# Sending the maxima rows from ScalarE and weighing an item's last banks at its own end, in three attentions of an eight-core kernel

## The chip, the cores and the metric

The kernel runs on all 8 cores of one Trainium2 chip, one launch, the same program on every core with its own share of the data; the cores exchange nothing. The metric is device time in microseconds (us) of the slowest core. Before the change three runs took 1332.82 to 1337.3 us, median 1334.19.

The engines of a core are told by these names: TensorE (PE; PEld are its weight loads), VectorE (DVE), ScalarE (ACT), GpSimd (POOL) and SyncE (SP), which here only issues transfers. Each engine runs its own instructions in order and waits for the others on semaphores.

## The reference, cut to what matters

The model has four layers; each computes `x = x + s * silu(f)` from the normed `xn`, with an attention `s` and a feed-forward part `f`. The diff touches the attentions of layers 0, 1 and 3 (a0, a1, a3 below). Layer 0's, cut:

```python
def _L0_attn_ref(x, w_qkv, w_o):            # 2 batches, 1024 tokens, 16 heads of 8
    q, k, v = ...                           # projections, rotary on q and k
    allowed = (j <= i) & (j >= i - 64)
    bias = jnp.where(allowed, 0.0, -jnp.inf)
    scores = einsum('bhqd,bhkd->bhqk', q, k) * 8 ** (-0.5) + bias
    attn = softmax(scores, axis=-1)
    out = einsum('bhqk,bhkd->bhqd', attn, v)
    return out.reshape(B, S, 128) @ w_o
```

Layer 1's attention is causal over all 1024 keys, for the core's own batch. Layer 3's is not masked; it has two softmaxes per head whose results are subtracted, and a core computes only its own 256 queries.

## The kernel before, in words

Each of the three attentions is an instance of `TiledAttention` and runs the same `tiled` functions, one per engine. The work is cut into items. An item is four heads (eight half heads in a3) with all their queries: 8 items in a0 (2 batches by 4 groups of heads, called steps there), 4 in a1, 4 in a3.

An item is computed in two passes.

The first pass finds each query's maximum. TensorE computes scores into a ring of two double banks of PSUM (`ring_use`, L880), VectorE takes their maxima (`maximum`, L1827; the reductions are L1835, L1841 and L1847), and at the end TensorE turns the maxima over (L890). ScalarE writes the negated maxima's high part in bf16 (`high`, L1456, instruction L1462), VectorE the low part (`low`, L1862, instruction L1867). These two are the "maxima rows". Four small transfers (`max_rows`, L614, L623 in a0 and L627 in a1 and a3) copy them into rows of the item's Q tile, where K has rows of ones, so that the second pass's matmuls subtract the maximum by themselves.

The second pass computes the logits again, transposed, one bank at a time (`logits`, L914; the first matmul of a bank is L867 in a0, and the others are L868 to L875, in a1 and a3 L933). The first bank of an item waits for the item's rows. ScalarE turns each bank into probabilities (L1492); three PSUM banks take turns, so TensorE can be three banks ahead. Four banks (four heads) are a pack: an item of a0 has 2 packs, of a1 10, of a3 8. `weigh` (L938, matmuls L961 in a0, L970 otherwise) multiplies a pack's probabilities with V into the one bank of sums; in a1 it also waits for GpSimd's mask of the diagonal (L2409). ScalarE's `take` (L1465, instruction L1475) copies the sums out and frees that bank. V has a column of ones, so the sums hold the softmax's denominators too.

The first pass of item i+1 and the start of item i+2 run between the banks of item i (`a.sent` says after which bank). Each item's turned maxima come in the first half of the item before, so `high` of item i+1 stands on ScalarE after a given bank (`a.high_after`): in a0 after the item's fifth of eight.

The order of weighing: a pack is weighed two banks into the next pack, and the last pack of an item two banks into the next item:

```python
if (i or q) and j == a.perbank - 2:
    weigh(*divmod(i * a.packs + q - 1, a.packs))
```

SyncE's queue is written out by hand (`attention`, L579). In the loop over items it does, in this order: `max_rows(i)`, which waits for VectorE's low part; `write_back` (L643), which writes the reciprocals of an earlier step's denominators to DRAM; `gather` (L636), which collects the denominators of step i-2 and waits for its last `take`; `fill` (L596, instruction L610), which loads a coming step's Q and K into the slot of a finished one and waits for that step's last weighing; at item 2 of a0 the weights of the next layer (`fetch`, L576); and `spread_out` (L649, instruction L654), which reads the reciprocals back, copied over 32 partitions. The spread of step s waits until the multiply of step s-1 is done.

That multiply (`even`, L732, instruction L738) runs on GpSimd in a0 and a3 and on VectorE in a1. VectorE makes the reciprocals (`inverted`, L1811, instruction L1816) between its maxima: in a0 step s's after the last maximum of item s+3. The attention's end (`post`, L993) multiplies the last step directly and runs the output projection (L1006), which needs the multiplies of all steps.

Of the kernel before, what the change touches and what calls it, by code (L numbers as in the profile page):

```python
# [242 lines left out]
def build(nc, w, out):  # L243
    with ExitStack() as ctx:
# [111 lines left out]
        c = Carver()  # L356
# [3 lines left out]
        c = Carver(c.at)  # L360
# [14 lines left out]
        for l in range(DEPTH):  # L375
            c = Carver()
# [9 lines left out]
        c = Carver(BF.work_at)  # L386
# [6 lines left out]
        c = Carver(a1_weights)  # L393
# [5 lines left out]
        c = Carver(3 * TOK)  # L399
# [11 lines left out]
        c = Carver(ARENA - F1_WEIGHTS)  # L411
# [3 lines left out]
        c = Carver()  # L415
# [156 lines left out]
        def _(sp):  # L572
# [6 lines left out]
            def attention(a, e, B, meanwhile=()):  # L579
# [31 lines left out]
                              .then_inc(e["kq"][s % a.slots].sem, 16)  # L611


                def max_rows(i):  # L614
                    s, qbs = a.items[i]
                    sp.wait_ge(*e["maxed"](a.turned(i)))
                    t = slice(qbs[0] * a.block, (qbs[-1] + 1) * a.block)
                    step, n = a.max_row(1) - a.max_row(0), a.tall * a.tiles
                    for k, part in enumerate((B.hi, B.lo)):
                        row = a.max_row(0) + k  # L620
                        if a.window:
                            for r in range(a.tiles):
                                sp.dma_start(B.Q[row + r * step:row + r * step + 1, s % a.slots, :, t], part[r * n:(r + 1) * n, i % 2, :]) \  # L623
                                  .then_inc(e["rows"].sem, 16)
                            continue
                        for c in range(a.chunks):
                            sp.dma_start(B.Q[row:row + (a.tiles - 1) * step + 1:step, s % a.slots, c, t], part[c * n:(c + 1) * n, i % 2, :]) \  # L627
                              .then_inc(e["rows"].sem, 16)

                spill(0, 0, 1)  # L630
                sp.wait_ge(*e["parts"](16 * 6))
                sp.wait_ge(*e["zeroed"](1 + a.window))
# [30 lines left out]
                if a.batches == 1:  # L663
                    fill(2)
                for i in range(len(a.items)):
                    max_rows(i)
                    if i == 0 and a.batches > 1:
                        fill(2)
                        spill(1, 0, 4)
                        fill(3)  # L670
# [76 lines left out]
        def _(pe):  # L747
# [85 lines left out]
            def tiled(a, e, B, between=None, sums_free=None, beside=None):  # L833
# [146 lines left out]
                for i in range(len(a.items)):  # L980
                    for n in range(a.total):
                        q, j = divmod(n, a.perbank)
                        logits(i, q, j)
                        for use in a.sent.get(i * a.total + n, ()):
                            ring_use(*use)
                        if i * a.total + n in similar_at:
                            beside(similar_at[i * a.total + n])
                        if (i or q) and j == a.perbank - 2:
                            weigh(*divmod(i * a.packs + q - 1, a.packs))
                weigh(len(a.items) - 1, a.packs - 1)  # L990


            def post(a, e, B, wo):  # L993
# [372 lines left out]
        def _(act):  # L1366
# [72 lines left out]
            def tiled(a, e, B, after_values=None, after_maxima=None, first_lists=None, softened=None):  # L1439
# [13 lines left out]
                    after_values()  # L1453


                def high(i):  # L1456
                    r = a.order[i, a.ring - 1]
                    n = a.tall * a.heads
# [16 lines left out]
                    act.activation(B.o[:, half, g, t], bank[a.sum_banks[f % len(a.sum_banks)]][:, 0:a.block], ACT.Copy).then_inc(e["taken"].sem, 1)  # L1475

                high(0)
                if after_maxima:
                    after_maxima()
                if a.batches == 1:  # L1480
                    act.wait_ge(*e["parts"](16 * 6 * 2))
                for i in range(len(a.items)):
                    quads = a.quads[a.items[i][1]]
                    for q in range(a.packs):
                        cols = BL if a.window else sum(x[2] - x[1] for x in quads[q][2])
                        quad = i * a.packs + q
                        for j in range(a.perbank):
# [5 lines left out]
                               .then_inc(e["probs"].sem, 1)  # L1493
                            if n in a.high_after:
                                high(a.high_after[n])
                            if n - 1 in similar_at:
                                first_lists(similar_at[n - 1])
                            if n in soft:
                                softened(soft[n])
                            if j == a.perbank - 1 and quad:  # L1500
                                last = divmod(quad - 1, a.packs)
                                if a.quads[a.items[last[0]][1]][last[1]][4]:
                                    take(*last)
                take(len(a.items) - 1, a.packs - 1)


            def post(a, e, B, bias=None):
# [1069 lines left out]
```

## Time and profile before

The profiled execution took 1331.88 us; its slowest core, number 6, has a span of 1330.2 us from first to last instruction (the other cores 1318.7 to 1328.6). The page of core 6:

| engine | busy us | share of the span | share of the chain that ended last |
|---|---|---|---|
| TensorE, matmul | 978.9 | 74% | 43% |
| VectorE | 758.5 | 57% | 20% |
| ScalarE | 578.5 | 43% | 7% |
| GpSimd | 240.3 | 18% | 1% |
| SyncE's queue | issues only | | 14% |
| DMA | | 21.4% of 16 engines | 9% |

The busy share is an average over stages. The chain is followed back from the last instruction, at each step to what released it. An idle time in a timeline stands in brackets at the instruction that ended it, with what released it. The granted clock is TensorE's, as a part of 2.4 GHz; 0.50 is 1.2 GHz.

By the windows of the trace a0 (58 to 245 us) keeps TensorE busy for 122.16 of 187 us, a1 (812 to 965) for 130.27 of 153, a3 (1187 to 1327) for 116.65 of 140.

### The profile page before, as it was taken

How to read it: one execution, taken by the hardware profiler on the slowest of the kernel's cores; microseconds unless marked ns; L12 is line 12 of the kernel's file. 1: busy time of each engine (PE TensorE's matmuls, PEld its weight loads, DVE VectorE, ACT ScalarE, POOL GpSimd, SP SyncE). 2: the span in 40 equal slices, each digit the busy share in tenths (PEclk: the TensorE clock that was granted, in tenths of full speed). 3: DMA queues.
4: the chain of work that ended last, by engine and by line, in shares of the span. 5: the costliest groups of instructions: out<-in, count | busy, mean ns of one | idle time of the engine just before them, and what ended most of it. 6: DMA issues, size and time to landing. Idle time of an engine off the chain costs nothing.

```text
span 1330.2 us, 23351 instructions; the slowest of 8 cores (1318.7 to 1330.2 us)
## 1 busy us (share of the span) xinstructions
PE 978.9 (74%) x9198; PEld 525.0 (39%) x9198; DVE 758.5 (57%) x1509; ACT 578.5 (43%) x1384; POOL 240.3 (18%) x254
## 2 busy tenths in 40 slices
PE   5565775876967897787687667997895447596996
PEld 2333442335435333543533244332245334272343
DVE  2732221575674458557644655876669991456751
ACT  3323332356455335645633412675540002343685
POOL 2100011550540027036002001223200004000001
PEclk9768778888988898898898775999885557796998
DMA  3566311151151005205240070100000004120000
GB/s 99 136 153 162 67 56 51 30 123 37 40 123 49 0 29 120 65 18 121 50 154 0 1 168 0 25 3 25 27 1 2 1 1 142 27 81 1 17 11 21
DMA packets 45597, 74.37 MB, mean 56 GB/s; under 512 B 13743, under 2 KB 18008, under 8 KB 44720
## 3 DMA queue, kind: packets, MB, share of 16 engines
q1 hardware_dynamic: 45488, 72.88, 21.4%
q8 instruction: 73, 1.20, 0.4%
q14 instruction: 36, 0.29, 0.1%
HBM read 36.06 MB, written 11.72 MB: 36 GB/s over the span
## 4 chain that ended last, share of the span: by engine, by line
PE 43%; DVE 20%; SPq 14%; DMA 9%; ACT 7%; issue 6%; POOL 1%; PEld 0%; PEldq 0%; ACTq 0%; DVEq 0%
SPq L709 9%; DMA arena<-arena 5%; PE psum L970 4%; PE psum L933 4%; DMA arena<-dens 3%; PE psum L900 3%; DVE m_part L1847 3%; DVE arena L1994 2%; PE psum L1107 2%; PE psum L790 2%; PE psum L805 2%; PE psum L1123 2%; PE psum L1125 2%; PE psum L1131 2%; PE psum L773 2%
## 5 line engine op out<-in xcount | busy, mean ns | idle before, releaser
L1492 ACT ACTIVATE arena<-psum 128x512 f32<-128x512 f32 (+1 forms) x352 | 187.7, 582 | 165.8 <-PE psum L875 89.6
L1847 DVE TENSOR_REDUCE m_part<-psum 128x2 f32<-128x1024 f32 (+1 forms) x128 | 146.8, 1185 | 43.3 <-PE psum L900 30.1
L2434 POOL TENSOR_TENSOR arena<-arena 128x512 f32<-128x512 f32 x64 | 108.0, 1703 | 257.6 <-DVE arena L1994 257.2
L933 PE MATMUL psum<-arena 128*128 128x256 bf16 (+2 forms) x448 | 95.7, 313 | 18.5 <-ACT arena L1492 8.5
L1428 ACT ACTIVATE arena<-psum,arena 128x128 f32<-128x128 f32 x256 | 91.2, 430 | 27.0 <-DVE arena L1800 27.0
L1994 DVE SCALAR_TENSOR_TENSOR arena<-psum,arena 128x512 f32<-128x512 f32 x128 | 86.9, 744 | 14.2 <-ACT arena L1576 11.6
L773 PE MATMUL psum<-arena 64*64 64x128 f32 x1024 | 47.7, 339 | 53.7 <-DMA arena<-arena 30.3
L970 PE MATMUL psum<-arena 128*32 128x256 f32 (+3 forms) x896 | 76.7, 448 | 4.5 <-POOL arena L2409 3.6
L738 POOL TENSOR_TENSOR arena<-arena 128x1024 f32<-128x1024 f32 (+1 forms) x13 | 20.7, 1601 | 326.5 <-DMA arena<-dens 326.5
L1797 DVE TENSOR_REDUCE arena<-psum 128x8 f32<-128x1024 f32 x32 | 39.2, 1224 | 64.3 <-PE psum L777 63.8
L900 PE MATMUL psum<-arena 24*128 24x512 bf16 (+4 forms) x320 | 59.1, 386 | 13.6 <-DVE m_part L1847 6.1
L2409 POOL TENSOR_SCALAR_AFFINE_SELECT arena<-arena 128x128 f32<-128x128 f32 x128 | 36.4, 309 | 176.7 <-ACT arena L1492 176.6
L933 PEld LDWEIGHTS psum<-arena 128*128 128x128 bf16 x448 | 33.5, 99 | 86.8 <-ACT arena L1492 48.2
L1428 ACT ACTIVATION_READ_ACCUMULATOR arena<-psum,arena 128x1 f32 x256 | 67.5, 270 | 0.0
L1094 PE MATMUL psum<-hT,arena 128*128 128x512 f32 x128 | 60.5, 595 | 6.6 <-DVE hT L1942 5.0
L773 PEld LDWEIGHTS psum<-arena 64*64 64x64 f32 x1024 | 37.8, 170 | 64.6 <-issue 35.0
L1253 PE MATMUL psum<-arena 128*128 128x16 bf16 x1536 | 41.2, 172 | 28.6 <-issue 27.8
L1835 DVE TENSOR_REDUCE m_all<-psum 128x8 f32<-128x1024 f32 x32 | 38.8, 1218 | 37.5 <-PE psum L856 25.1
L1576 ACT ACTIVATE arena<-psum 128x1024 f32<-128x1024 f32 x32 | 32.8, 1024 | 51.9 <-PE psum L1094 51.9
L1253 PEld LDWEIGHTS psum<-arena 128*128 128x128 bf16 x1536 | 40.8, 101 | 31.9 <-issue 31.8
L1976 DVE SCALAR_TENSOR_TENSOR arena<-arena 128x1024 f32<-128x1024 f32 x32 | 49.4, 1545 | 4.6 <-POOL arena L2434 4.6
L790 PE MATMUL psum<-w_ident,arena 128*128 128x128 f32 x256 | 39.3, 304 | 13.2 <-DVE arena L1784 8.7
(284 smaller groups left out, 1886.0 us busy)
## 6 DMA issues: line engine op xcount, KB each, us to landing
arena<-arena SPq DMA_DIRECT2D x256, 64.0 KB, 2.0
arena<-parts SPq DMA_DIRECT2D x48, 192.0 KB, 8.2
arena<-arena SPq DMA_DIRECT2D x60, 128.0 KB, 2.4
arena<-dens SPq DMA_DIRECT2D x10, 512.0 KB
arena<-in_f_w SPq DMA_DIRECT2D x2, 2048.0 KB
parts<-arena SPq DMA_DIRECT2D x5, 576.0 KB, 4.2
arena<-in_f_tab SPq DMA_DIRECT2D x1, 2048.0 KB
parts<-arena SPq DMA_DIRECT2D x10, 192.0 KB, 4.0
```

The lines of the kernel that those rows point to most:

```text
L709: sp.dma_start((BF.Q, BF.K)[x][row:row + 32, 2 * four + h // 2, blk(n)], staged[32 * h:32 * h + 32, i % 4, half, :]) \
L773: pe.matmul(dst[HALF * h:HALF * h + HALF, r * BL + g * P:r * BL + (g + 1) * P].rearrange("p (k x) -> p k x", k=2), BF.Q[rows, g, u * P + H ...
L790: mm = pe.transpose(bank[4 + r][:, g * P:(g + 1) * P], BF.P[:, u % 4, r, g, :], R["ident"][:, :])
L900: mm = pe.matmul(dst[:, at:at + x1 - x0], B.Q[a.key_rows(h, False), slot, c, qt * P:(qt + 1) * P], keys_of(h, False, slot, c, slice(x0, x1 ...
L933: mm = pe.matmul(dst[:, at:at + q1 - q0], keys_of(r, True, slot, c, slice(kt * P, (kt + 1) * P)), B.Q[a.key_rows(r, True), slot, c, base + ...
L970: mm = pe.matmul(dst[r, q0:q1], B.V[:, b, g, kt, r], p, start=first and k == 0, stop=last and k == len(segs) - 1, skip_group_check=True)
L1253: mm = pe.matmul(bank[2 * v + q][:, at_s * 2 * KEY_LOW:(at_s + 1) * 2 * KEY_LOW], onea[:, v, t, :, e], onew[:, x, v, t, :, e], start=(x == ...
L1428: act.activation(BF.P[:, u % 4, r, g, :], score_ring[u % 2][:, r * BL + g * P:r * BL + (g + 1) * P], ACT.Exp, bias=BF.low[:, u, r, g:g + 1 ...
L1492: act.activation(B.PT[:, n % 8, 0:cols], bank[a.logit_banks[n % len(a.logit_banks)]][:, 0:cols], ACT.Exp, scale=a.scale) \
L1847: dve.tensor_reduce(row[:, h0:h1 + 1:h1 - h0], score_ring[r % 2].rearrange("p (r x) -> p r x", r=2)[:, :, 0:x1 - x0], AX_X, ALU.max).then_ ...
L1994: dve.scalar_tensor_tensor(out=into, in0=bank[2 * (i % 2) + half], scalar=V[:, 2 * x + half:2 * x + half + 1], in1=table, op0=ALU.mult, op ...
L2434: pool.tensor_tensor(by_cos[:, i % 2, half], by_cos[:, i % 2, half], by_sin[:, i % 2, half], op).then_inc(e["sum"].sem, 1)
```

## The change

`max_rows` moves from SyncE's program to ScalarE's, with the same four transfers per item. ScalarE sends the first item's rows right after `high(0)` and those of a later item one bank after that item's `high`; it waits for VectorE's low part first. SyncE keeps one wait for item 0's low part in a0, ahead of the fill that follows it. The last pack of an item is weighed at the end of that item's own banks instead of two banks into the next item, and its `take` follows there.

```diff
@@ SyncE: attention, loop over the items @@
                 for i in range(len(a.items)):
-                    max_rows(i)
                     if i == 0 and a.batches > 1:
+                        sp.wait_ge(*e["maxed"](a.turned(0)))
                         fill(2)
                         spill(1, 0, 4)
                         fill(3)
@@ TensorE: tiled @@
                         if i * a.total + n in similar_at:
                             beside(similar_at[i * a.total + n])
-                        if (i or q) and j == a.perbank - 2:
-                            weigh(*divmod(i * a.packs + q - 1, a.packs))
-                weigh(len(a.items) - 1, a.packs - 1)
+                        if q >= 1 and j == a.perbank - 2:
+                            weigh(i, q - 1)
+                    weigh(i, a.packs - 1)
@@ ScalarE: tiled @@
+                def max_rows(i):
+                    s, qbs = a.items[i]
+                    act.wait_ge(*e["maxed"](a.turned(i)))
...
+                        if a.window:
+                            for r in range(a.tiles):
+                                act.dma_start(B.Q[row + r * step:row + r * step + 1, s % a.slots, :, t], part[r * n:(r + 1) * n, i % 2, :]) \
+                                  .then_inc(e["rows"].sem, 16)
+                            continue
+                        for c in range(a.chunks):
+                            act.dma_start(B.Q[row:row + (a.tiles - 1) * step + 1:step, s % a.slots, c, t], part[c * n:(c + 1) * n, i % 2, :]) \
+                              .then_inc(e["rows"].sem, 16)
...
                 high(0)
+                max_rows(0)
...
                             if n in a.high_after:
                                 high(a.high_after[n])
+                            if n - 1 in a.high_after:
+                                max_rows(a.high_after[n - 1])
...
-                            if j == a.perbank - 1 and quad:
-                                last = divmod(quad - 1, a.packs)
-                                if a.quads[a.items[last[0]][1]][last[1]][4]:
-                                    take(*last)
-                take(len(a.items) - 1, a.packs - 1)
+                            if j == a.perbank - 1 and q >= 1 and quads[q - 1][4]:
+                                take(i, q - 1)
+                    take(i, a.packs - 1)
```

## Rows read from the trace of the kernel before

**Rows 1.** Chain that ended last, 50 to 260 us: start us, length us, what.
```profile
124.60 10.34 DMA arena<-arena
...
189.95 8.32 DMA arena<-dens
...
235.34 9.22 PE psum L1006 x16
```

**Rows 2.** Waits, whole span: us in total, times, longest us.
```profile
PE psum L867 <- DMA arena<-arena: 41.5, 8, 14.2
```

**Rows 3.** Timeline of PE: start us, us, engine line op, operands [idle before <-releaser].
```profile
94.99 0.29 PE L867 MATMUL psum<-w_masks,w_identb 128*128 128x128 bf16 x1 [4.96 <-DMA arena<-arena]
...
99.58 1.91 PE L961 MATMUL psum<-arena 128*16 128x64 f32 x64
...
106.26 1.09 PE L961 MATMUL psum<-arena 128*16 128x64 f32 x64
...
110.38 0.23 PE L867 MATMUL psum<-w_masks,w_identb 128*128 128x128 bf16 x1 [1.60 <-DMA arena<-arena]
...
134.99 0.29 PE L867 MATMUL psum<-w_masks,w_identb 128*128 128x128 bf16 x1 [14.24 <-DMA arena<-arena]
```

**Rows 4.** Timeline of SP's queue in a0, columns as in rows 3.
```profile
114.17 3.17 SPq L610 DMA_DIRECT2D arena<-parts  x4
117.38 0.43 SPq L576 DMA_DIRECT2D arena<-in_f_qk  x1
...
122.09 3.10 SPq L623 DMA_DIRECT2D arena<-arena  x4
...
142.97 0.57 SPq L654 DMA_DIRECT2D arena<-dens  x1
...
161.16 1.73 SPq L610 DMA_DIRECT2D arena<-parts  x4
163.01 0.57 SPq L654 DMA_DIRECT2D arena<-dens  x1
```

**Rows 5.** Timeline of POOL in a0, its multiplies.
```profile
154.00 2.35 POOL L738 TENSOR_TENSOR arena<-arena 128x1024 f32<-128x1024 f32 x1 [84.97 <-DMA arena<-dens]
174.66 2.34 POOL L738 TENSOR_TENSOR arena<-arena 128x1024 f32<-128x1024 f32 x1 [18.31 <-DMA arena<-dens]
185.94 2.36 POOL L738 TENSOR_TENSOR arena<-arena 128x1024 f32<-128x1024 f32 x1 [8.94 <-DMA arena<-dens]
```

**Rows 6.** A window: start:end, us, busy us by engine, PEclk, DMA share, GB/s.
```profile
96.00:100.00 4.00, 4.00 (x64) 2.51 (x63) 1.23 (x1) 1.50 (x3) 0.00 (x0) 0.50 0.00 0
```

**Rows 7.** Timeline of ACT in a0.
```profile
92.35 0.60 ACT L1475 ACTIVATE arena<-psum 128x512 f32<-128x512 f32 x1 [2.44 <-DMA parts<-arena]
...
108.06 0.60 ACT L1492 ACTIVATE arena<-psum 128x512 f32<-128x512 f32 x1 [1.85 <-PE psum L875]
```

**Rows 8.** Timeline of DVE in a0, the reciprocal of step 1.
```profile
135.21 0.55 DVE L1816 RECIPROCAL arena<-arena 64x64 f32<-64x64 f32 x1 [13.19 <-DMA dens<-arena]
```

**Rows 9.** The page's costliest groups: busy us, mean ns | idle before, releaser.
```profile
L1835 DVE TENSOR_REDUCE m_all<-psum 128x8 f32<-128x1024 f32 x32 | 38.8, 1218 | 37.5 <-PE psum L856 25.1
```

**Rows 10.** Instructions of L623 and L627: duration ns min/median/max, first and last start.
```profile
L623 SPq DMA_DIRECT2D arena<-arena x32: 508/589/1661, 69.7 to 195.1; - x32
...
L627 SPq DMA_DIRECT2D arena<-arena x32: 495/520/607, 817.8 to 1286.2; - x32
```

**Rows 11.** Timeline of PE, the last weighing of a1 and of a3.
```profile
950.26 0.64 PE L970 MATMUL psum<-arena 128*32 128x256 f32 x8 [0.99 <-POOL arena L2409]
...
1311.67 1.07 PE L970 MATMUL psum<-arena 128*32 128x256 f32 x16 [0.69 <-ACT arena L1492]
```

**Rows 12.** Timelines of DVE and of SP's queue in a1.
```profile
894.18 0.53 DVE L1816 RECIPROCAL arena<-arena 64x64 f32<-64x64 f32 x1
...
909.73 0.51 SPq L646 DMA_DIRECT2D dens<-arena  x1
...
919.15 3.02 DVE L738 TENSOR_TENSOR arena<-arena 128x1024 f32<-128x1024 f32 x1 [3.39 <-DMA arena<-dens]
```

More of the change, by code:

```diff
@@ L611, in fill @@
                               .then_inc(e["kq"][s % a.slots].sem, 16)
[L614 to L628, printed above, removed]
                 spill(0, 0, 1)
@@ L1453, in tiled @@
                     after_values()
+                def max_rows(i):
+                    s, qbs = a.items[i]
+                    act.wait_ge(*e["maxed"](a.turned(i)))
+                    t = slice(qbs[0] * a.block, (qbs[-1] + 1) * a.block)
+                    step, n = a.max_row(1) - a.max_row(0), a.tall * a.tiles
+                    for k, part in enumerate((B.hi, B.lo)):
+                        row = a.max_row(0) + k
+                        if a.window:
[6 more added lines that the diff above has]
+                              .then_inc(e["rows"].sem, 16)
                 def high(i):
```

## The prediction

> **What bounds the kernel now.** I read the page first: TensorE is busy 74% of the span, but its chain of waits holds 14% of SyncE's queue, 9% of DMA and 20% of VectorE, so no engine is the bound over the whole. The diff touches three stretches only, the attentions a0 (58 to 245 us), a1 (812 to 965) and a3 (1187 to 1327), so I opened the chain there. In a0 the chain shows two regimes. Up to item 5 it runs through the maxima rows, 10.34 us of a transfer before item 3. From 189.95 on it runs through "spread" transfers of reciprocals (8.32 us the first), GpSimd's multiply behind each, and ends at 235.34 in a0's output projection [rows 1]. The list of waits says the same of TensorE: the first matmul of an item's logits (L867) idled 41.5 us on transfers, 8 times, 14.2 the longest [rows 2]. In TensorE's timeline these are the idles in brackets: 4.96 before item 1, 1.60 before item 2, 14.24 before item 3 [rows 3]. SyncE's timeline shows why: item 3's four rows leave at 122.09, behind the next layer's weights (L576, from 117.38), and land only when those have drained [rows 3, 4].
>
> So a0 has a chain of its own behind TensorE: SyncE spreads step 0 at 142.97, GpSimd starts on it at 154.00, and the next spread waits for GpSimd [rows 4, 5]. The end of a0 is the start of that chain plus seven rounds; what TensorE gains counts only so far as it moves that start.
>
> **The change part by part.** The sum is made against the profiled execution: 1331.88 us, span 1330.2; the median of the runs is 2.3 above it.
>
> *Weighing at the own item's end, a0.* The weighing takes 1.91 us in item 1, while the granted clock is 0.50 (1.2 GHz), and 1.09 once it has risen [rows 3, 6]. It leaves the next item, where it stood on TensorE's path, and fills the wait for the rows. At items 0/1: ScalarE's copy of the first sums waits for a spill and ends at 92.35 + 0.60 = 92.95 [rows 7]; the one bank of sums is free then, so the weighing ends at 92.95 + 1.91 = 94.9, when item 1 began anyhow (94.99). Item 1 ran from there to 110.38 - 1.60 = 108.78 [rows 3]; without the 1.91 it ends at 106.8. Its second weighing waits for the last exponential and a copy (0.5, from the copy's 0.60 and what overlaps) and ends at 106.8 + 0.5 + 1.09 = 108.4.
>
> *SyncE.* Step 5's fill waits for that weighing: 108.4 instead of 114.17, so the weights behind it leave 5.8 us earlier, at 111.6 [rows 4]. VectorE's reciprocal of step 1, whose denominators are queued behind the weights, then comes at 135.21 - 5.8 = 129.4 instead of 135.21 [rows 8]. Step 0's denominators are written back just ahead of these, so spread 0 can leave at 129.7. Before, it left at 142.97, because the fill ahead of it in program order waited for a weighing inside the delayed item 3; that weighing now comes near 120, so this cover is gone and the weights are what is late.
>
> *The rounds.* Spread 0 to GpSimd's start is 11.0, its multiply 2.35 [rows 4, 5]: 129.7 + 13.4 = 143.1. Spread 1 also waits in program order for step 7's fill, hence for item 3's second weighing. VectorE holds item 3 until its reciprocal is done: 129.4 + 0.55 + one maximum, 1.22, gives 131.2 [rows 8, 9]; then about 3.5 of 8 banks at half clock, (108.78 - 94.99) x 3.5/8 = 6.0 [rows 3], with waits for the held exponentials some 3 more, and the weighing 1.91: 142.2. The fill is issued in 1.85 (161.16 to 163.01 [rows 4]): spread 1 leaves at 144.1. From there the old gaps: to spread 2, 174.66 + 2.34 - 163.01 = 14.0; to spread 3, 185.94 + 2.36 - 177.0 = 11.3; from spread 3 to the projection, 235.34 - 189.95 = 45.4 [rows 1, 4, 5]. End: 144.1 + 70.7 = 214.8, so a0 gives 20.5. Bounds: 5.8, if only the weights' shift came through, and 21.5, if the fill did not gate spread 1. I take 20, near the walk.
>
> *Rows sent by ScalarE.* No transfer of ScalarE stands in this trace. From SyncE an issue takes 0.589 us in a0 and 0.520 in a1 and a3 [rows 10]; four per item, 16 items. Bounds for the time they hold ScalarE: 0 (beside its idle time) and 1.661 each, SyncE's slowest row. I take SyncE's medians, 2.4 and 2.1 us per item. Behind them on ScalarE stand the next exponential, the copy of sums and, through the three logit banks, TensorE. ScalarE also waits there for VectorE's low part, a short operation that the exponential ahead of it covers. In a0 the 2.4 us lie in ScalarE's idle time (1.85 in item 1, right where they fall [rows 7]) and under the chain of spreads: nothing. In a1 and a3 TensorE can be three banks ahead, three exponentials of 0.60 or 1.8 us [rows 7], so 0.3 an item remains; the first item's lie where TensorE waits for the rows anyhow. Three items each: 0.9 and 0.9.
>
> *Weighing at the end, a1 and a3.* Here the rows are not late, so TensorE now drains: it waits for the last exponential, in a1 for GpSimd's mask too. The end of each attention shows the price: 0.99 and 0.69 idle [rows 11]. Three boundaries each: 3.0 and 2.1. Bounds: 0 (where ring work hides it) and 1.7 (the weighing beside it uncovered as well).
>
> *Step 0's write-back in a1.* Its reciprocal is ready at 894.7, but SyncE stood in the rows' wait of item 3 and wrote it at 909.73; VectorE then idled 3.39 for that spread [rows 12]. This idle goes, and a1's end hangs on VectorE; but VectorE itself comes later by the 3.9 us of drains and issues. a1: -3.4 + 3.9 = +0.5, bounds -3.4 and +8. a3 has no such stall on its path: +3.0, bounds 0 and +9.
>
> **Sum.** -20 + 0.5 + 3.0 = -16.5; 1331.88 - 16.5 = 1315.4, as a median 1318.
>
> **The rivals.**
> 1. *The rows still land behind SyncE's transfers.* For it: before item 3 the transfers ran at once for all engines, and four small rows waited 10 us [rows 1]. Against: the wait was behind one queue. Then item 3 begins when the weights drain, 129.4, not near 120, and its second weighing comes at 129.4 + 13.8 = 143.2 plus 1.85: spread 1 leaves at 145.1, one later. The chain of spreads hides the rest: 1319. By the Trainium skill (DMA: Bandwidth & Descriptors, "Issuing engines are not separate DMA queues") another issuing engine saves only issue time, since the same 16 engines do the work; by that rule this rival holds. The same page ("Queues, rings and completion order") has each DMA engine take turns between queues packet by packet, which speaks for the forecast. No row here has a second queue of this size.
> 2. *Spread 0 leaves early and lands late.* It now stands behind the tail of the weights and a fill that could not start before them. For it: a spread with a fill just ahead took 11.0 and 11.65 us to GpSimd, one without 8.32 [rows 1, 4, 5]. Against: its denominators come back only once they have drained. If the 10.34 us that item 3's rows waited come on top, spread 1 leaves ten later than the 143.1, at 153.5, and a0 gives 10 to 11: 1328.
> 3. *The rounds close up.* No gate at spread 1 (21.5), later rounds 11.3 instead of 12 (3 more), a1 keeps its 3.4, and ring work hides a3's drains: -24.5 - 3.4 + 0.9 = -27, 1307 as a median.
> 4. *Slower: ScalarE's issues hold the exponentials.* Place: the six later items of a1 and a3, 24 issues. With drains (5.1) and a0's 20, they decide from (20 - 5.1)/24 = 0.62 us exposed each, that is, above SyncE's own median with nothing hidden. At 1 us: -20 + 5.1 + 24 = +9, 1343. For it: SyncE's 1.661 row; against: that one was in a0, with its queue full.
>
> **Chances.** Forecast 0.46, rival 1 0.16, rival 2 0.18, rival 3 0.12, rival 4 0.08. The range goes from 1307 (rival 3) to 1330 (rival 2 with a few us of exposed issues); it leaves rival 4 and a tail below outside. The likeliest case's own range is 1312 to 1324. A measurement of this kernel tells 0.3% (4 us) from no change: faster is below 1330.2, 0.86; same 0.06 (the slow end of rival 2); slower 0.08.
>
> **What would show each step.** Right: L867's idle of 41.5 us falls below 20 and none is near 14; a weighing stands between an item's last logits and the next L867; the weights leave near 112, spread 0 near 130, spread 1 near 144, the projection's second half near 215; ScalarE's issues take 0.5 to 0.6 us; VectorE's reciprocal of step 1 still idles, near 129; a1 and a3 together are 2 to 6 us longer. Wrong: spread 0 not before 138; issues of 1 us and more on ScalarE with TensorE idle behind them; a1 or a3 longer by over 8 us each.

## The result, and the profile after

The kernel became about 1.5% faster. Four runs of the changed kernel took 1310.07 to 1324.61 us, median 1313.1; four of the kernel before, beside them, 1332.82 to 1365.94, median 1335.74. The ratio is 0.9852, 95% interval 0.9812 to 0.9892. The prediction was 1318 with a range of 1307 to 1330. The profiled execution of the changed kernel took 1315.65 us, 16.2 below that of before; its slowest core is core 2, where before it was core 6.

The page of the changed kernel, core 2: span, busy time of TensorE (share of the span, instructions), ScalarE's new DMA queue, and the shares in the chain that ended last.

```profile
span 1313.9 us, 23339 instructions; the slowest of 8 cores (1293.7 to 1313.9 us)
PE 981.2 (75%) x9186; PEld 524.4 (40%) x9198; DVE 757.2 (58%) x1509; ACT 578.3 (44%) x1384; POOL 239.4 (18%) x254
...
q10 hardware_dynamic: 1504, 0.23, 0.1%
...
PE 46%; DVE 18%; SPq 14%; ACT 8%; issue 6%; DMA 5%; ACTq 2%; POOL 1%; PEld 0%; PEldq 0%; DVEq 0%
```

TensorE does the same work. Transfers fell from 9% of the chain to 5%, VectorE from 20% to 18%, and a new entry stands there: ACTq, 2%, most of it ScalarE's issuing of the rows. The two pages are of different cores, so these shares show a direction only.

For a0 I read core 6 in both kernels: its first high part comes at 69.26 us (69.09 before), so the times can be laid side by side. SyncE's timeline on core 6 of the changed kernel (columns as in [rows 4]; L576 is the first of the weights, L630 the write-back, L638 the spreads):

```profile
105.64 2.08 SPq L610 DMA_DIRECT2D arena<-parts  x4
107.76 0.43 SPq L576 DMA_DIRECT2D arena<-in_f_qk  x1
...
112.33 0.63 SPq L630 DMA_DIRECT2D dens<-arena  x1
113.00 0.64 SPq L624 DMA_DIRECT2D arena<-arena  x1
119.78 2.38 SPq L610 DMA_DIRECT2D arena<-parts  x4
128.19 0.55 SPq L638 DMA_DIRECT2D arena<-dens  x1
...
140.37 2.87 SPq L610 DMA_DIRECT2D arena<-parts  x4
143.34 0.54 SPq L638 DMA_DIRECT2D arena<-dens  x1
157.01 0.54 SPq L638 DMA_DIRECT2D arena<-dens  x1
167.86 0.53 SPq L638 DMA_DIRECT2D arena<-dens  x1
...
202.83 0.53 SPq L638 DMA_DIRECT2D arena<-dens  x1
```

The weights leave at 107.76 instead of 117.38, the first spread at 128.19 instead of 142.97, the second at 143.34 instead of 163.01 [rows 4]. Every later round keeps that lead. On the same core, VectorE's reciprocal of step 1 and three lines of TensorE: item 0's and item 3's first matmul of logits, and the second half of the output projection (L990, before L1006).

```profile
128.27 0.54 DVE L1818 RECIPROCAL arena<-arena 64x64 f32<-64x64 f32 x1 [9.22 <-DMA dens<-arena]
```

```profile
76.61 0.26 PE L851 MATMUL psum<-w_masks,w_identb 128*128 128x128 bf16 x1 [7.39 <-DMA arena<-arena]
...
123.55 0.29 PE L851 MATMUL psum<-w_masks,w_identb 128*128 128x128 bf16 x1 [3.82 <-DMA arena<-arena]
...
212.76 8.58 PE L990 MATMUL psum<-arena 128*128 128x512 f32 x16 [13.69 <-POOL arena L722]
```

The first of these lines is item 0: its rows came later than before, 7.39 us of idle time instead of 4.44, on every core (7.2 to 7.9, before 4.4). SyncE now sends the fill (step 2's Q and K) at the same moment as ScalarE sends the rows, 69.86; before, it sent the fill behind them, at 72.28. In a3, where no fill is sent then, the first item is not later (its first copy of sums comes 29.1 us after its high part in both kernels, core 2). TensorE still waits for item 3's rows, but 3.8 us instead of 14.24 [rows 3], and the second half of the projection starts at 212.76 instead of 235.34 [rows 1]. It waits for GpSimd's last multiply in both kernels: the chain of spreads still ends a0, only earlier.

To see where the gain lies I take the length of each attention on every core, from ScalarE's first high part to its last copy of the projected result (both in ScalarE's timeline), and the median over the 8 cores of the profiled execution. The table holds all kernels of this study; each ratio is to runs of the kernel before on the same chip.

| kernel | a0 | a1 | a3 | median us | ratio, 95% interval |
|---|---|---|---|---|---|
| before | 172.2 | 148.3 | 118.2 | 1335.74 | |
| changed | 148.6 | 144.7 | 124.4 | 1313.1 | 0.9852 [0.9812, 0.9892] |
| changed, run again | 151.9 | 146.0 | 124.1 | 1317.47 | 0.9849 [0.9800, 0.9898] |
| rows by ScalarE alone | 155.5 | 145.1 | 120.8 | 1324.8 | 0.9892 [0.9834, 0.9950] |
| weighing at own end alone | 159.0 | 150.6 | 121.1 | 1332.39 | 0.9914 [0.9863, 0.9965] |
| changed, weights by ScalarE | 145.8 | 153.1 | 125.0 | 1322.34 | 0.9842 [0.9764, 0.9920] |
| changed, weights late | 144.7 | 146.0 | 124.1 | 1320.19 | 0.9843 [0.9770, 0.9915] |
| changed, weights early | 149.4 | 146.7 | 124.4 | 1320.27 | 0.9893 [0.9829, 0.9957] |
| changed, weights last | 139.7 | 153.8 | 124.4 | 1311.25 | 0.9795 [0.9758, 0.9832] |
| weights early, a1 and a3 cut back | 148.4 | 144.3 | 120.7 | 1314.74 | 0.9839 [0.9797, 0.9880] |
| weights last, a1 and a3 cut back | 138.4 | 145.4 | 117.7 | 1308.3 | 0.9782 [0.9735, 0.9829] |

The medians are over all runs, while the ratios leave executions with a disturbed die out; the kernel before had medians of 1335.74 to 1342.23 in these batches. So ratios are compared, and the stage lengths are the sharper measure: a3 repeats within 0.3 us between two runs of the changed kernel, a0 within 3.3. The changed kernel's balance is a0 -23.6, a1 -3.5, a3 +6.2.

### The profile page after: what moved, and what is told of

Same layout as the page of the kernel before. It is cut to its first block, busy times and chain, and to the rows that moved or that the text cites. A ratio compares the mean times of both kernels' runs of the same rounds, so it can differ in the third digit from the quotient of the medians.

```text
span 1313.9 us, 23339 instructions; the slowest of 8 cores (1293.7 to 1313.9 us)
## 1 busy us (share of the span) xinstructions
PE 981.2 (75%) x9186; PEld 524.4 (40%) x9198; DVE 757.2 (58%) x1509; ACT 578.3 (44%) x1384; POOL 239.4 (18%) x254
## 4 chain that ended last, share of the span: by engine, by line
PE 46%; DVE 18%; SPq 14%; ACT 8%; issue 6%; DMA 5%; ACTq 2%; POOL 1%; PEld 0%; PEldq 0%; DVEq 0%
SPq L693 10%; PE psum L954 5%; PE psum L917 4%; DVE m_part L1849 3%; PE psum L884 3%; DVE arena L1996 2%; PE psum L1091 2%; DMA arena<-arena 2%; PE psum L774 2%; ACT arena L1494 2%; PE psum L789 2%; PE psum L1107 2%; PE psum L1115 2%; PE psum L1109 2%; PE psum L757 2%
## 5 line engine op out<-in xcount | busy, mean ns | idle before, releaser
L917 PE MATMUL psum<-arena 128*128 128x256 bf16 (+3 forms) x436 | 92.5, 308 | 13.3 <-issue 6.8
L1996 DVE SCALAR_TENSOR_TENSOR arena<-psum,arena 128x512 f32<-128x512 f32 x128 | 86.9, 744 | 15.8 <-ACT arena L1578 13.1
L757 PEld LDWEIGHTS psum<-arena 64*64 64x64 f32 x1024 | 37.7, 170 | 65.3 <-issue 35.4
L774 PE MATMUL psum<-w_ident,arena 128*128 128x128 f32 x256 | 38.8, 302 | 13.5 <-DVE arena L1786 8.9
```

What stands on the lines that cost most here:

```text
L757: pe.matmul(dst[HALF * h:HALF * h + HALF, r * BL + g * P:r * BL + (g + 1) * P].rearrange("p (k x) -> p k x", k=2), BF.Q[rows, g, u * P + H ...
L774: mm = pe.transpose(bank[4 + r][:, g * P:(g + 1) * P], BF.P[:, u % 4, r, g, :], R["ident"][:, :])
L917: mm = pe.matmul(dst[:, at:at + q1 - q0], keys_of(r, True, slot, c, slice(kt * P, (kt + 1) * P)), B.Q[a.key_rows(r, True), slot, c, base + ...
L1996: dve.scalar_tensor_tensor(out=into, in0=bank[2 * (i % 2) + half], scalar=V[:, 2 * x + half:2 * x + half + 1], in1=table, op0=ALU.mult, op ...
```

## The experiments

My theory: a0 is a chain of spreads, and what decides is when the next layer's weights leave SyncE's queue and drain. The rival: the late rows were themselves the cost. The edits are shown against the changed kernel, cut, and where the kernels choose by a switch, written out.

**The two halves alone.** First the rows by ScalarE in all three attentions, with the weighing left in the next item:

```diff
-                        if q >= 1 and j == a.perbank - 2:
-                            weigh(i, q - 1)
-                    weigh(i, a.packs - 1)
+                        if (i or q) and j == a.perbank - 2:
+                            weigh(*divmod(i * a.packs + q - 1, a.packs))
+                weigh(len(a.items) - 1, a.packs - 1)
```

(and ScalarE's copies of sums back to their old places). 

> The change's first half alone: ScalarE sends the maxima rows in all three attentions; the weighing stands in the next item, as before. Theory A (the chain of spreads decides a0, and what counts is when the next layer's weights leave SyncE's queue): the weights leave only about 1 us earlier than before (they still wait for a weighing inside item 2), so spread 0 leaves near 134 to 138 and spread 1 near 150; a0 gives 13 to 16 of the changed kernel's 23.5 us. Theory B (the late rows themselves were the cost): the rows land at once here too, so a0 gives 20 or more. In a1 SyncE no longer stands in a wait for rows, so step 0's denominators are written back near 895 instead of 910 and a1 is 2 to 4 us shorter under both. a3 shows the price of the issues alone: by the prediction +0.9; if the issues are what makes the changed kernel's a3 6.2 us longer, +4 or more.

Then the weighing at the item's own end, with SyncE sending the rows as before:

```diff
-                high(0)
-                max_rows(0)
+                high(0)
...
                 for i in range(len(a.items)):
+                    max_rows(i)
```

> The change's second half alone: the weighing of an item's last four banks stands at the item's own end in all three attentions; SyncE sends the rows, as before. Theory A: the weights leave SyncE's queue near 107 to 112, as in the changed kernel, so spread 0 leaves near 130 and a0 gives 15 to 19, although item 3's rows still stand behind the weights and TensorE still waits over 10 us for them. Theory B (late rows are the cost): the wait before item 3 stays, so a0 gives less than 8. In a1 the late write-back stays and the drains come on top: +2 to +4. a3 shows the price of the drains alone: by the prediction +2.1; if the drains are what makes the changed kernel's a3 6.2 us longer, +4 or more.

a0 gave 16.7 us with the rows alone and 13.2 with the weighing alone: 29.9 added up, against 23.6 for both. They share part of the gain, and the first spread shows which part. Medians over the cores, us after the first high part: it leaves at 73.3 before, at 61.1 with the rows alone, at 60.7 with the weighing alone, at 56.5 with both. Either half alone takes the weights out early enough (47.7 before, 43.4, 41.7, and 37.7 with both), and the first spread follows them by 17.7 to 19.0 in the last three kernels. The second spread, which waits for a fill behind item 3's weighing, needs both: 93.0, 78.6, 80.1, 73.6.

The rival loses against the second kernel: there item 3's rows still stand behind the weights, TensorE still waits 8.1 to 10.8 us for them (11.2 to 14.2 before; the line is of core 5), and a0 is 13 us shorter all the same. That alone does not decide, for the waits at the other items fell too. But TensorE's idle time on rows over all of a0 is 22.7 to 27.3 us with the rows alone and 13.5 to 19.8 with the weighing alone (36.7 to 42.8 before), and the kernel that waits less has the longer a0: 159.0 against 155.5. So the wait for rows does not by itself set a0's length; what is left of it in the changed kernel still costs something, as shown further down.

```profile
129.00 0.29 PE L872 MATMUL psum<-w_masks,w_identb 128*128 128x128 bf16 x1 [10.79 <-DMA arena<-arena]
```

My own numbers missed. I had let the weights leave only 1 us earlier with the rows alone; it was 4.3, because the rows also bring items 1 and 2 forward, and a0 gave 16.7, above my 13 to 16. The weighing alone was to give 15 to 19 and gave 13.2, below it.

In a3 the halves nearly add: +2.6 for the issues, +3.0 for the drains (TensorE waiting at an item's end for the last exponential), +6.2 together (5.6 added up). ScalarE's timeline on core 2 of the first kernel shows the issues' price at the last item's boundary:

```profile
1262.07 0.25 ACT L1485 ACTIVATE arena<-psum 16x128 bf16<-16x128 f32 x1
1262.65 0.60 ACT L1517 ACTIVATE arena<-psum 128x512 f32<-128x512 f32 x1 [0.33 <-PE psum L938]
1262.67 2.27 ACTq L1475 DMA_DIRECT2D arena<-arena  x4
1264.98 0.38 ACT L1498 ACTIVATE arena<-psum 128x256 f32<-128x256 f32 x1 [1.74 <-issue]
1265.26 3.75 ACT L1517 ACTIVATE arena<-psum 128x512 f32<-128x512 f32 x7
```

and the same place before, core 2:

```profile
1280.31 0.25 ACT L1462 ACTIVATE arena<-psum 16x128 bf16<-16x128 f32 x1
1280.88 0.60 ACT L1492 ACTIVATE arena<-psum 128x512 f32<-128x512 f32 x1 [0.32 <-PE psum L933]
1281.38 0.38 ACT L1475 ACTIVATE arena<-psum 128x256 f32<-128x256 f32 x1
1281.64 3.76 ACT L1492 ACTIVATE arena<-psum 128x512 f32<-128x512 f32 x7
```

From the high part to the copy of sums it takes 2.91 us with the issues and 1.07 without. Four transfers hold ScalarE for 2.27, and the copy behind them, which TensorE's next weighing waits for, comes 1.84 late. Followed from copy to copy on core 2, the three boundaries cost 0.46, 0.48 and 1.84: at the first two the exponentials catch up, at the third they don't. The drains, followed the same way on core 2 of the second kernel, cost 0.7, 0.8 and 1.1.

a1 gave 3.2 with the rows alone and lost 2.3 with the weighing alone. On core 2, from copy to copy up to item 3's first copy, the issues add 1.9 (0.3, 0.6, 0.6 and 0.3), then 5.7 is gained at once. Most of this is the stall of [rows 12], which the write-back that SyncE no longer holds takes away: before, on core 2, VectorE idled 4.14 for the spread and its multiply took 2.26; with the rows alone it did not wait and the multiply took 1.21.

**The weights in another queue.** If the weights decide, where they stand should be worth something. In the changed kernel ScalarE sends them behind item 1's copy of sums:

```diff
                     take(i, a.packs - 1)
+                    if a.name == "a0" and i == 1:
+                        for g in ("f00_first", "f00", "f0_tables"):
+                            for name in groups[g]:
+                                act.dma_start(R[name], w[name]).then_inc(load_done[g].sem, 16)
```

> The changed kernel, with the nine transfers of the next layer's weights sent by ScalarE behind item 1's copy of sums (near 105) instead of by SyncE at item 2. Theory A in the form 'one queue is worked off in order': step 0's write-back and step 1's denominators no longer stand behind the weights, VectorE's reciprocal of step 1 comes near 118, spread 0 leaves near 118 to 120 instead of 128.2, and a0 ends 6 to 10 us earlier: 1304 to 1308. Rival (the weights fill the same DMA engines whatever queue they are in, so the small transfers behind them still wait): the reciprocal stays near 127 to 130 and a0 within 2 us of the changed kernel, 1313.

a0 was 2.9 shorter than in the changed kernel's first run, within what that kernel repeats to, and the first spread left no earlier (57.6 against 56.5; I had expected it 8 to 10 earlier by the theory). By itself that doesn't decide, for a new wait came in: ScalarE issued nine transfers while its exponentials waited, and TensorE behind them (core 4, ScalarE and then TensorE):

```profile
109.69 1.57 ACT L1514 ACTIVATE arena<-psum 128x512 f32<-128x512 f32 x3 [4.40 <-issue]
```

```profile
110.35 0.29 PE L869 MATMUL psum<-w_masks,w_identb 128*128 128x128 bf16 x1 [3.06 <-ACT arena L1514]
```

What tells more is how long step 0's write-back took. The list of DMA issues in that stretch (KB each, us from issue to landing): in the changed kernel, core 2, where the weights stand ahead of it in its own queue;

```profile
dens<-arena SPq DMA_DIRECT2D x1, 16.0 KB, 15.6
```

with the weights in ScalarE's queue, core 4;

```profile
dens<-arena SPq DMA_DIRECT2D x1, 16.0 KB, 9.9
```

and with no weights near it (the next kernel, core 4).

```profile
dens<-arena SPq DMA_DIRECT2D x1, 16.0 KB, 5.0
```

A fill of four 192 KB transfers stands ahead of it in all three. Core 2 is a long case: over the eight cores the medians are 13.0 (11.3 to 15.8), 9.8 (9.2 to 10.7) and 5.0 (4.4 to 5.3). So transfers that only run beside the write-back cost it about 5 us (5.0 to 9.8), and standing behind them in one queue costs more. How much more these numbers give only roughly, because the write-back left 4.6 to 5.9 us after the first weight in the first kernel and 1.8 to 3.2 us after it in the second. The same holds of item 3's rows: 8.1 to 10.8 us of idle time from SyncE's queue behind the weights, 0.8 to 5.6 from ScalarE's queue beside them, none where there are no weights. An issuer that nothing on the chain waits for was not tried.

The Trainium skill (DMA: Bandwidth & Descriptors, "Issuing engines are not separate DMA queues") says that transfers of all issuing engines run on the same 16 DMA engines and mix there, and that a second issuer saves issue time alone. These runs agree with the first part (5.0 to 9.8 us with the weights in another queue). They differ from the second, for the small transfers also landed sooner (13.0 to 9.8 us). That fits "Queues, rings and completion order" on the same page, by which each DMA engine takes turns between the queues that have work for it; the turns themselves no trace here shows.

**The weights late.** In the changed kernel, SyncE's own queue, but behind a0's last spread:

```diff
-                    if i == 2:
-                        for group in meanwhile:
-                            fetch(group)
...
                         write_back(s)
                         spread_out(s)
+                for group in meanwhile:
+                    fetch(group)
```

> The changed kernel, with the next layer's weights still in SyncE's queue but behind a0's last spread (near 200) instead of at item 2. If the weights' 15 us of transfers are what sets the start of the chain of spreads, by either way (queue or DMA engines): spread 0 leaves near 118 to 120, spread 1 near 132 to 135, a0 ends 6 to 10 us earlier; the weights land about 215, near the next layer's start, which may take back some us: 1304 to 1310. If spread 0 is held by something else (the low part of item 3 on VectorE, the weighing), it stays near 126 to 128 and the time is 1313 or more.

The weights did set the start of the chain: the first spread left at 49.7 after the first high part (56.5 in the changed kernel), the last at 117.8 (128.3). But a0 was only 3.9 shorter, where I had expected 6 to 10. The chain that ended a0 shows where 6.9 us went, core 4 (start, us, what):

```profile
187.31 14.91 DMA arena<-dens
202.23 0.07 issue
202.29 2.35 POOL arena L742
204.64 0.04 issue
204.69 9.67 PE psum L1011 x16
```

and the same of the changed kernel, core 2:

```profile
201.25 8.03 DMA arena<-dens
209.29 0.07 issue
209.35 2.35 POOL arena L722
211.70 0.04 issue
211.75 9.27 PE psum L990 x16
```

The spread was issued ahead of the weights in the same queue, and still took 14.91 instead of 8.03 with them behind it. The place in the queue did not protect it. Over the eight cores the time from this spread's issue to GpSimd's start is 11.3 to 15.4, median 12.6, against 7.5 to 9.5, median 8.0, so the usual loss is 4.6 and core 4's is among the largest.

**The weights early.** One item earlier, behind item 1's gathering:

```diff
-                    if i == 2:
+                    if i == 1:
                         for group in meanwhile:
                             fetch(group)
```

> The changed kernel, with the next layer's weights still in SyncE's queue but one item earlier: behind item 1's gathering of denominators (about 27 us after the first high part, instead of 37.7), ahead of step 5's fill, which SyncE holds back until item 1's last weighing anyhow. The fourth run took a0's first spread 6.8 us and its last 10.5 us earlier when the weights were moved behind them, but the last spread then took 14.9 us beside the weights instead of 8.0. If the weights' transfers delay whatever runs beside them, in their queue or not, here they run beside only the small rows of item 2: spread 0 comes 5 to 7 us earlier (near 50 after the first high part), the last spread 8 to 10 earlier, it keeps its 8 us, and a0 is 7 to 10 us shorter: near 140, about 1304. Rival: item 2's rows and the fill of step 5 are late instead, by the same amount; a0 stays within 3 us of the changed kernel's 148.6.

The rival held: a0 149.4, no gain. The first spread came later (61.0), for now item 2's rows ran beside the weights: TensorE idled 2.0 to 7.1 us for them, where it had not waited in the changed kernel. The first spread stands behind a fill that waits for item 2's last weighing, and that ended at 127.66 on core 4, where the line is from:

```profile
110.57 0.29 PE L872 MATMUL psum<-w_masks,w_identb 128*128 128x128 bf16 x1 [7.10 <-DMA arena<-arena]
```

**The weights once the last spread has landed.**

```diff
                         spread_out(s)
+                if meanwhile:
+                    sp.wait_ge(*po["back"](16 * a.halves * (a.steps - 1)))
+                for group in meanwhile:
+                    fetch(group)
```

> As the fourth run, but SyncE waits until a0's last spread has landed before it sends the weights. If the 6.9 us that the last spread lost in the fourth run came from sharing the DMA engines with the weights, it takes 8 us again here and a0 ends 10 us earlier than in the changed kernel (near 138 to 139); the weights then land some 15 us after the spread, 3 to 5 us after a0's end, and the next layer's first matmuls wait for them: 1306 to 1309. If the last spread stays near 15 us, something else held it.

The last spread took 7.6 again (from its issue at 187.11 on core 4 to the weights' issue at 194.74, which waits for it), and over the eight cores 7.5 to 9.8 from its issue to GpSimd's start. a0 fell to 139.7, 8.9 below the changed kernel. The next layer's first matmul now waits for the weights, 2.82 us, where it waited 2.37 for its own input in the changed kernel:

```profile
208.83 3.64 PE L1101 MATMUL psum<-hT,arena 128*128 128x512 f32 x4 [2.82 <-DMA arena<-in_f_near]
```

So it was the weights' transfers beside it that had held the last spread, and the weights fit into the gap behind the chain almost for nothing. The median was 1311.25, not the 1306 to 1309 expected; by the ratio, taken from the first result's 1335.74, it is 1308.4, inside. In the profiled execution, 1314.51, a1 took 153 to 159 on six of the cores. The windows of a1, core 4 and then core 6 (PE busy, granted clock, DMA share, GB/s):

```profile
780.00:930.00 150.00, 132.09 (x823) 0.85 0.07 18
```

```profile
780.00:930.00 150.00, 128.48 (x838) 0.98 0.07 18
```

Core 6, at 0.98, took 144.0; core 4, at 0.85, took 154.5, with the same program. The two levels, 1.2 and 2.4 GHz, are mixed in these means. Why the clock is granted so differently to cores with the same work stays open; the kernels with the weights sent by ScalarE and with the weights early, and the next two, show an a1 of over 153 on two to four cores each.

**Putting the parts together.** First with the weights at item 1, and the change kept only where it paid: both halves in a0, the rows alone in a1, a3 as before.

```diff
-ACT_ROWS = ('a0', 'a1', 'a3')
-OWN_END = ('a0', 'a1', 'a3')
+ACT_ROWS = ('a0', 'a1')
+OWN_END = ('a0',)
```

> The fifth run's place for the weights; both halves of the change in a0; in a1 ScalarE sends the rows and the weighing stands as before; a3 wholly as before. By the stage lengths so far the change cost a3 6.2 us (2.6 for the issues, 3.0 for the drains) and gave a1 3.5, of which the rows alone gave 3.2. So a3 goes back to 118.2, a1 stays near 145, and the time is the fifth run's less 6: 1298 if a0 gives 9, 1307 if a0 stays. Rival: a3's 6.2 us are not of its own code but of when the cores reach it; then a3 stays near 124.

a3 came back to 120.7 (117.7 on two cores), a1 stayed at 144.3, a0 at 148.4: 1314.74. The 2.9 us between the two values of a3 are not of its code, which is that of the kernel before (117.8 to 118.4). Of these 2.3 are there by the second copy of sums, which starts 44.4 us after the first high part on core 0 and 42.1 on core 2; the copies behind it come 2.3 later too, and the rest is added behind the last copy. From 20 to 30 us after the first high part TensorE was granted 0.50 on core 0 and 0.93 on core 2. In the kernel with the rows alone a3's 120.7 came about otherwise, at the boundaries shown above; core 2 began there like the kernel before. So stage lengths can be compared only where the granted clock is alike. Then with the weights sent last, beside the changed kernel run again:

> The sixth run's place for the weights (sent once a0's last spread has landed), both halves of the change in a0, in a1 only the rows by ScalarE, a3 wholly as before. The two gains lie in different stages and should add: a0 near 139.7 as in the sixth run, a3 back at 118 to 120.7 as in the seventh, a1 near 145 where the clock is granted as in the changed kernel. That is 9 us and 4 to 6 us less than the changed kernel: 1298 to 1303. If the gains don't add (a later stage waits for all cores, or the weights for the slowest core), the time is that of the sixth run, 1307 to 1311.

> The changed kernel itself, run beside the eighth: 1313 by its first four runs, a0 148.6, a1 144.7, a3 124.4 by the medians over the cores; it shows how far these stage lengths repeat (a3 within 0.5, a0 within 3; a1 follows the granted clock and may stand 8 to 10 us apart between cores).

By the medians the gains add in the stages: a0 138.4, a1 145.4, a3 117.7, against 151.9, 146.0 and 124.1 of the changed kernel on the same chip. The median is 1308.3 against 1317.47, the ratios 0.9782 and 0.9849. The intervals overlap (0.9735 to 0.9829 and 0.9800 to 0.9898), so the gain over the changed kernel is shown by the stages and likely, not settled, in the whole time; its size is less than I expected (1298 to 1303). In the profiled run the slowest core had the longer a1 again (157.2).

## Why the prediction came out as it did

**In a0 the chain of spreads was the one I had, its sum 2 to 4 us small, by errors that partly cancel.** On core 6, predicted and measured: weights 111.6 and 107.76; reciprocal of step 1 129.4 and 128.27; spread 0 129.7 and 128.19; spread 1 144.1 and 143.34; spread 2 158.1 and 157.01; spread 3 169.4 and 167.86; projection's second half 214.8 and 212.76. So a0's -20 was 22.6 on this core and 23.6 by the medians.

The mis-sized term is the weights' 5.8, which was 9.6. I had item 1 run at half clock as before [rows 6]. The windows of TensorE over the same ten microseconds, before and after, core 6 (busy, granted clock, DMA share, GB/s):

```profile
94.00:104.00 10.00, 9.01 (x153) 0.55 0.10 26
```

```profile
94.00:104.00 10.00, 9.53 (x220) 1.00 0.44 85
```

The idle time of 4.96 ahead of item 1 [rows 3] had cost itself and then a stretch mostly at 1.2 GHz. On the eight cores this stretch was granted 0.52 to 0.77 before and 1.00 after. With the rows there in time TensorE stayed busy, at 2.4 GHz, and item 1's last weighing began at 104.50 and took 1.09: it ended at 105.6, where I had 108.4. I had moved the idle time out of the walk and left its clock in. That is 2.8 of the 3.8 us; the other 1.1 is the fill ahead of the weights, issued in 2.1 us instead of 3.2. Of the 3.8 us won here only 1.5 reached the first spread, since the weights then needed longer to drain (20.4 from issue to spread, 18.1 in my walk).

**Rows that land at once: the step that failed in a0.** I had none of item 3's wait left and let VectorE's reciprocal hold item 3 instead; rival 1 had all of the wait, and had the chain of spreads hide it but for 1 us. Measured were 3.82 us of 14.24 on core 6 and 0.8 to 5.6 on the eight cores, and it is not hidden. The chain that ended last, core 6 of the changed kernel, on the way to the second spread (start, us, what):

```profile
114.27 9.23 DMA arena<-arena
123.50 0.05 issue
123.55 0.29 PE psum L851
...
139.23 1.12 PE psum L945 x64
140.35 0.02 issue
140.37 0.31 SPq L610
...
143.34 11.18 DMA arena<-dens
```

Item 3 began when its rows had landed and ran on at half clock (0.50 from 124 to 134 us). Its second weighing let the fill go at 140.37, and the second spread stood behind the fill. GpSimd's first multiply was over 4.05 us before that spread (3.6 to 6.7 on the eight cores), so the spread waited for the fill alone. The chain goes through item 3's rows on seven of the eight cores, and on the same seven TensorE did not wait for VectorE in item 3. So my 144.1 for the second spread, 143.34 measured, is near partly by luck. Where the weights were late and item 3 did not wait, the second spread followed the first by 12.5 us, against 17.1 in the changed kernel (medians).

In all L851 idled 13.9 us on transfers (core 6; 9.6 to 14.7 on the eight), where L867 had idled 41.5 [rows 2] and I had asked for less than 20. Half of it is item 0's wait, which grew by 3 us: I had priced the first item's issues at nothing and did not see that the fill would run beside its rows. What that cost the chain was not tested.

**Rival 2** (the first spread leaves early and lands late) did not come: GpSimd's multiply began 9.1 after it on core 2 (137.28 - 128.21). But its mechanism is real, and the weights-late kernel met it at the last spread, with 6.9 us. **Rival 3**: the rounds did close up a little: from spread 3 to the projection 44.9 instead of 45.4, from spread 1 to spread 3 24.5 instead of 25.3.

**ScalarE's issues: mostly hidden in a0, exposed more than said elsewhere.** In a0 I had nothing for them; on the chain that ended last they hold 3.0 to 9.0 us of a0 on the eight cores, where SyncE's issues of the rows held 13.6 before (core 6). The time of one was right: median 611 ns in a0 and 542 in a1 and a3 on core 2, longest 1330 and 1098. The step that failed here is "three exponentials ahead, so 0.3 an item remains". a3's three later items paid 0.46, 0.48 and 1.84, in all 2.8 against 0.9 (both on core 2, with the rows alone); a1's paid 0.6, 0.6 and 0.3, and 0.3 came ahead of them, in all 1.9 against 0.9. What stands behind the issues is not only the next exponential, but at the last boundary the copy of sums, for which TensorE waits directly; no bank ahead covers that. Rival 4 had this mechanism, at a price that was not reached: 0.09 to 0.16 us an issue at most boundaries and 0.46 at a3's last (1.84 / 4), below its 0.62.

**Drains: near in a3, too dear in a1.** In a3 2.6 on core 2 (3.0 by the medians) against 2.1. In a1 I had 3.0; the weighing alone added 0.8, 0.8 and nothing at its three boundaries on core 2, 1.6 in all. What covers them there was not tested.

**Step 0's write-back in a1: the direction right, the size small.** It left 80.5 us after the first high part on core 2 (874.56 - 794.02), before at 92.5 on core 6 (909.73 - 817.20). I gave it the 3.39 of VectorE's wait [rows 12] and let 3.9 of drains and issues come on top. It gave 5.7 on core 2, for the multiply behind the wait became shorter too, so a1 came out at -3.5 (-2.3 when run again) where I had +0.5, at the lower end of its bounds (-3.4). Why that multiply became shorter was not tested. SyncE's line on core 2 of the changed kernel:

```profile
874.56 0.52 SPq L630 DMA_DIRECT2D dens<-arena  x1
```

So the sum of -16.5 met -20.9 in the stages: a0 gave 3.6 and a1 4 more than I had, a3 cost 3.2 more. The time came out within 5 us of the forecast partly by luck, since a3's error runs against the other two. That the two profiled executions differ by 16.2 is no proof of the sum: it compares the slowest core of one with another core of the other.

## What to carry to other kernels

When you remove an idle stretch of TensorE from a walk, take the clock that followed it out too: read the granted clock before and after that stretch. Here the transfers on the critical chain were delayed by large ones that ran beside them, also from another queue and also when the large ones were issued behind them; look for a gap in the chain and make the large ones wait for it. A change that helps the stage with the late transfer can cost a stage that has none: apply it stage by stage, and price an issue on a compute engine by what stands directly behind it.

## What the runs showed of the hardware that I had not expected

- A 512 KB spread issued ahead of the weights in the same queue took 14.91 us on core 4 instead of 8.03 without them (core 2), and 4.6 us longer by the medians of the eight cores: being issued first did not keep its time.
- A 16 KB write-back took 13.0 us behind the weights in one queue, 9.8 with the weights in another, 5.0 without them (medians of eight cores).
- An issue on ScalarE took 502 to 1330 ns on core 2 of the changed kernel, 1630 at most on core 6, and four in a row held ScalarE for 2.1 to 3.8 us on the eight cores.
- In one execution cores with the same work were granted 0.83 to 0.98 of the clock over a1 (780 to 930 us), and a1 took 144 us on a core at 0.98 and 153 to 159 us on those at 0.83 to 0.86.
